# Bank outputs of two filtered convolutions added in place onto a seed

## What was changed

In the third stage X itself is the seed: VectorE adds bank 1 with the bias to the odd and the even pixels of X, then the other banks. The y ring, the copy on ScalarE and the addition on GpSimd go. In the fourth stage, for the second convolution, ScalarE writes the seed A x + t to the y ring instead of copying bank 1, VectorE adds the banks to it, and the scaling pass on ScalarE and one of the two passes of `add_x` go. Its scale is multiplied into the weights beforehand: a matmul of ones with a diagonal of the scales lays them out along the free axis, and VectorE multiplies the weights by it. The first convolution keeps its form. `part_stats` and `add_x` come one block after their block, no longer two.

```diff
 masked_conv
-                def add_x(q):
-                    pool.wait_ge(s_e, 4 * q + 4)
-                    pool.tensor_tensor(xrows(q), y[:, q % 2], xrows(q), ALU.add).then_inc(s_x, 1)
...
-                lo(0)
-                lo(1)
                 for q in range(NQ):
-                    if q + 2 < NQ:
-                        lo(q + 2)
-                    add_x(q)
+                    lo(q)
...
-                def first(q):
-                    act.wait_ge(s_m, 4 * q + 1)
-                    if q >= 2:
-                        act.wait_ge(s_x, q - 1)
-                    act.activation(yp[q % 2][:, :, 1], bank[4 * (q % 2) + 1][:, 0:PROD], ACT.Identity, bias=bsum[:])\
-                        .then_inc(s_s1, 1)
...
-                    e, o_ = yp[q % 2][:, :, 0], yp[q % 2][:, :, 1]
-                    dve.wait_ge(s_s1, q + 1)
+                    e, o_ = (xrows(q).rearrange("p (k e) -> p k e", e=2)[:, :, i] for i in range(2))
+                    dve.wait_ge(s_m, 4 * q + 1)
+                    dve.scalar_tensor_tensor(o_, ps[1], bsum[:], o_, ALU.add, ALU.add).then_inc(s_e, 1)
+                    dve.scalar_tensor_tensor(e, ps[1], bsum[:], e, ALU.add, ALU.add).then_inc(s_e, 1)
                     dve.wait_ge(s_m, 4 * q + 2)
-                    dve.tensor_tensor(e, ps[2], o_, ALU.add).then_inc(s_e, 1)
+                    dve.wait_ge(s_e, 6 * q + 1)
                     dve.scalar_tensor_tensor(o_, ps[2], -1.0, o_, ALU.mult, ALU.add).then_inc(s_e, 1)
+                    dve.wait_ge(s_e, 6 * q + 2)
+                    dve.tensor_tensor(e, ps[2], e, ALU.add).then_inc(s_e, 1)
                     dve.wait_ge(s_m, 4 * q + 3)
-                    dve.wait_ge(s_e, 4 * q + 1)
+                    dve.wait_ge(s_e, 6 * q + 4)
                     dve.tensor_tensor(e, ps[0], e, ALU.add).then_inc(s_e, 1)
...
-                    if q >= 2:
-                        part_stats(q - 2)
+                    if q:
+                        part_stats(q - 1)
...
                     if q >= 2:
-                        pe.wait_ge(s_s1, q - 1)
-                        pe.wait_ge(s_e, 4 * (q - 1))
+                        pe.wait_ge(s_e, 6 * (q - 1))
 conv_pair
                 def first(q):
-                    act.wait_ge(s_m, 4 * q + 1)
                     if q >= 2 and block_of(q - 2)[1]:
-                        act.wait_ge(s_f, 2 * nth(q - 2) + 2)
-                    act.activation(yp[q % 2][:, :, 1], bank[4 * (q % 2) + 1][:, 0:PROD], ACT.Copy).then_inc(s_s1, 1)
+                        act.wait_ge(s_f, nth(q - 2) + 1)
+                    n, i, b = block_of(q)
+                    if i:
+                        act.activation(y[:, q % 2], xrows(n, b), ACT.Identity, bias=tb[:, n:n + 1], scale=A[:, n:n + 1])\
+                            .then_inc(s_s1, 1)
+                    else:
+                        act.wait_ge(s_m, 4 * q + 1)
+                        act.activation(yp[q % 2][:, :, 1], bank[4 * (q % 2) + 1][:, 0:PROD], ACT.Copy).then_inc(s_s1, 1)
...
-                    act.wait_ge(s_e, 4 * q + 4)
-                    if i:
-                        act.activation(y[:, q % 2], y[:, q % 2], ACT.Identity, bias=tb[:, n:n + 1], scale=sv[:, 1:2])\
-                            .then_inc(s_sc, 1)
-                    else:
+                    if not i:
+                        act.wait_ge(s_e, formed(q) + 4)
...
+                dve.tensor_scalar(diag[:], diag[:], sv[:, 1:2], None, ALU.mult).then_inc(s_dg, 1)
...
+                    if block_of(q)[1]:
+                        dve.wait_ge(s_m, 4 * q + 1)
+                        dve.tensor_tensor(o_, ps[1], o_, ALU.add).then_inc(s_e, 1)
+                        dve.tensor_tensor(e, ps[1], e, ALU.add).then_inc(s_e, 1)
+                        dve.wait_ge(s_m, 4 * q + 2)
+                        dve.wait_ge(s_e, e0 + 1)
+                        dve.scalar_tensor_tensor(o_, ps[2], -1.0, o_, ALU.mult, ALU.add).then_inc(s_e, 1)
+                        dve.wait_ge(s_e, e0 + 2)
+                        dve.tensor_tensor(e, ps[2], e, ALU.add).then_inc(s_e, 1)
...
-                    dve.wait_ge(s_sc, nth(q) + 1)
-                    dve.scalar_tensor_tensor(y[:, q % 2], xrows(n, b), A[:, n:n + 1], y[:, q % 2], ALU.mult, ALU.add)\
-                        .then_inc(s_f, 1)
-                    dve.wait_ge(s_f, 2 * nth(q) + 1)
+                    dve.wait_ge(s_e, formed(q + 1))
                     dve.scalar_tensor_tensor(xrows(n, b), y[:, q % 2], 0.0, xrows(n, b), ALU.max, ALU.add).then_inc(s_f, 1)
...
+                dve.wait_ge(s_sr, 1)
+                dve.tensor_tensor(raw[1], raw[1], bank[6][:, 0:C].unsqueeze(1).to_broadcast([C, 9, C]), ALU.mult)\
+                    .then_inc(s_ws, 1)
+                dve.wait_ge(s_ws, 1)
                 split_points(dve, raw[1], raw[0].rearrange("p k c -> p (k c)"), u[1][0], u[1][1], s_u, SPLIT_STEPS)
...
-                    if q >= 2 and block_of(q - 2)[1]:
-                        add_x(q - 2)
+                        if block_of(q - 1)[1]:
+                            add_x(q - 1)
...
+                pe.matmul(bank[6][:, 0:C], ones[:], diag[:], start=True, stop=True).then_inc(s_sr, 1)
```

More of the change, by code:

```diff
@@ L725, in masked_conv @@
         v = sb("conv_v_ring", [C, 3, 2, 4, VLEN], F32R)
-        y = sb("conv_y_ring", [C, 2, PART])
         stats = sb("part_stats", [C, 2 * NRB, 6])
@@ L730, in masked_conv @@
         s_pt, s_hi, s_lo = sem("conv_points_ready"), sem("conv_points_hi_ready"), sem("conv_points_lo_ready")
-        s_m, s_s1, s_e, s_x = sem("conv_products_ready"), sem("conv_first_product_copied"), sem("conv_outputs_formed"), sem("conv_x_added")
-        yp = [y[:, i].rearrange("p (k e) -> p k e", e=2) for i in range(2)]
+        s_m, s_e = sem("conv_products_ready"), sem("conv_outputs_added")
         def xrows(q):
@@ L803, in _ @@
                 hi(1)
-                act.wait_ge(s_wr, 4)
                 for q in range(NQ):
                     n, b = divmod(q, NRB)
-                    first(q)
                     if q + 2 < NQ:
@@ L843, in outputs @@
                     ps = [bank[4 * (q % 2) + j][:, 0:PROD] for j in range(4)]
-                    e, o_ = yp[q % 2][:, :, 0], yp[q % 2][:, :, 1]
-                    dve.wait_ge(s_s1, q + 1)
+                    e, o_ = (xrows(q).rearrange("p (k e) -> p k e", e=2)[:, :, i] for i in range(2))
+                    dve.wait_ge(s_m, 4 * q + 1)
+                    dve.scalar_tensor_tensor(o_, ps[1], bsum[:], o_, ALU.add, ALU.add).then_inc(s_e, 1)
+                    dve.scalar_tensor_tensor(e, ps[1], bsum[:], e, ALU.add, ALU.add).then_inc(s_e, 1)
                     dve.wait_ge(s_m, 4 * q + 2)
-                    dve.tensor_tensor(e, ps[2], o_, ALU.add).then_inc(s_e, 1)
+                    dve.wait_ge(s_e, 6 * q + 1)
                     dve.scalar_tensor_tensor(o_, ps[2], -1.0, o_, ALU.mult, ALU.add).then_inc(s_e, 1)
+                    dve.wait_ge(s_e, 6 * q + 2)
+                    dve.tensor_tensor(e, ps[2], e, ALU.add).then_inc(s_e, 1)
                     dve.wait_ge(s_m, 4 * q + 3)
-                    dve.wait_ge(s_e, 4 * q + 1)
+                    dve.wait_ge(s_e, 6 * q + 4)
                     dve.tensor_tensor(e, ps[0], e, ALU.add).then_inc(s_e, 1)
                 def last_output(q):
-                    o_ = yp[q % 2][:, :, 1]
+                    o_ = xrows(q).rearrange("p (k e) -> p k e", e=2)[:, :, 1]
                     dve.wait_ge(s_m, 4 * q + 4)
-                    dve.wait_ge(s_e, 4 * q + 3)
+                    dve.wait_ge(s_e, 6 * q + 5)
                     dve.scalar_tensor_tensor(o_, bank[4 * (q % 2) + 3][:, 0:PROD], -1.0, o_, ALU.mult, ALU.add)\
@@ L861, in part_stats @@
                     n, b = divmod(q, NRB)
-                    dve.wait_ge(s_x, q + 1)
+                    dve.wait_ge(s_e, 6 * q + 6)
                     for h in range(2):
@@ L878, in _ @@
                     outputs(q)
-                    if q >= 2:
-                        part_stats(q - 2)
+                    if q:
+                        part_stats(q - 1)
                 last_output(NQ - 1)
-                part_stats(NQ - 2)
                 part_stats(NQ - 1)
@@ L912, in conv_pair @@
         root, tmp = sb("root", [C, 2]), sb("tmp", [C, 2])
+        ones, diag = sb("ones_square", [C, C]), sb("scale_diagonal", [C, C])
         u = [[sb(f"u{i}_{k}", [C, 12, C], F32R) for k in ("hi", "lo")] for i in (1, 2)]
@@ L922, in conv_pair @@
         s_m, s_s1, s_e = sem("products_ready"), sem("first_product_copied"), sem("outputs_formed")
-        s_mid, s_sc, s_f, s_st = sem("mid_ready"), sem("output_scaled"), sem("x_added"), sem("stored")
+        s_mid, s_f, s_st = sem("mid_ready"), sem("x_added"), sem("stored")
+        s_dg, s_sr, s_ws = sem("scale_diagonal_ready"), sem("scale_row_product"), sem("second_weights_scaled")
         o = out.rearrange("n c h w -> n c (h w)")
@@ L940, in xrows, with formed @@
             return X[:, n * HW + b * PART:n * HW + (b + 1) * PART]
```

(35 more changed lines are left out.)

## The program it belongs to

```python
# third layer: masked 3x3 convolution plus masked 1x1, plus bias
def _L2_conv_ref(x, w3, w1, b, p):
    m3 = (j - i) % p == 0
    out = conv3x3(x, w3 * m3)
    out = out + einsum('oi,bihw->bohw', w1 * ~m3, x)
    return out + b.sum(axis=1)[None, :, None, None]

# fourth layer: two 3x3 convolutions with batch norm, and its own residual
def _L3_conv_ref(x, ...):
    residual = x
    out = relu(_bn(conv3x3(x, w1), gamma1, beta1, mean1, var1))
    out = _bn(conv3x3(out, w2), gamma2, beta2, mean2, var2)
    return relu(out + residual)

x = x + _L0_conv_ref(_gn(x), ...)          # _gn: group norm, 32 groups
x = x + _L1_conv_ref(_gn(x), ...)
x = x + _L2_conv_ref(_gn(x), w3, w1, b, 4)
x = x + _L3_conv_ref(_gn(x), ...)
```

## Baseline

| | before |
|---|---|
| time, median of 3 (lowest to highest) | 3900.28 us (3899.26 to 3907.92) |
| profiled execution: its time / its span | 3898.74 us / 3897.0 us |
| busy PE (matmul) | 3509.7 us, 90% |
| busy DVE | 2500.8 us, 64% |
| busy ACT | 2177.0 us, 56% |
| busy POOL | 1837.3 us, 47% |

### Profiler output for the unedited kernel

How to read it: one execution, slowest core, us unless ns; L and a number is a source line. 1 busy time by engine, 2 the same in 40 slices (tenths; PEclk the granted TensorE clock), 3 DMA queues, 4 the chain that set the end, 5 groups by cost and what they waited for, 6 DMA issues and landing times. The chain is left out here.

```text
span 3897.0 us, 106851 instructions
## 1 busy us (share of the span) xinstructions
PE 3509.7 (90%) x30516; PEld 2922.8 (75%) x30516; DVE 2500.8 (64%) x6153; ACT 2177.0 (56%) x5985; POOL 1837.3 (47%) x2998
## 2 busy tenths in 40 slices
PE   6989898888889898969999999999999968779998
PEld 3555555555555555559999999999999967779888
DVE  4868687777868686853333333333333389989998
ACT  4878787887878787844443333333333334345554
POOL 2747374655647474720003333333334457756665
PEclk9999999999999999989999999999999979989999
DMA  6232222223131323211110000000012100000000
GB/s 214 63 96 71 88 78 90 76 63 97 53 111 51 110 56 103 64 65 48 48 49 0 0 0 0 0 0 0 0 33 64 43 10 1 1 19 28 34 34 34
DMA packets 202728, 194.25 MB, mean 50 GB/s; under 512 B 35728, under 2 KB 190992, under 8 KB 199312
## 3 DMA queue, kind: packets, MB, share of 16 engines
q1 hardware_dynamic: 171024, 177.08, 14.6%
q10 hardware_dynamic: 31360, 12.87, 1.2%
HBM read 123.24 MB, written 66.58 MB: 49 GB/s over the span
## 5 line engine op out<-in xcount | busy, mean ns | idle before, releaser
L196 PE MATMUL bank<-h,w_hh 128*128 128x128 f32 x8032 | 933.8, 275 | 0.0
L196 PEld LDWEIGHTS bank<-h,w_hh 128*128 128x128 f32 x8032 | 917.1, 192 | 0.0
L1567 ACT ACTIVATE Pr<-bank,nmx 128x256 f32<-128x256 f32 x1568 | 721.0, 472 | 191.5 <-DVE nmx L1666 187.9
L241 ACT ACTIVATE h<-bank,bg 128x128 f32<-128x128 f32 x1008 | 370.0, 367 | 818.7 <-PE bank L196 818.6
L1504 POOL TENSOR_TENSOR Pr<-Pr,rden 128x512 f32<-128x512 f32 (+1 forms) x784 | 660.5, 853 | 182.6 <-DVE rden L1726 135.8
L1666 DVE TENSOR_REDUCE nmx<-bank 128x1 f32<-128x256 f32 x1568 | 553.8, 414 | 96.5 <-PE bank L1829 92.5
L1494 POOL COPY kg<-kT 128x64 f32 x1568 | 303.1, 237 | 535.0 <-DMA row<-ix 299.6
L287 DVE SCALAR_TENSOR_TENSOR inp<-bank,b_in,tz 128x256 f32<-128x256 f32 x196 | 85.8, 479 | 697.5 <-ACT tz L224 697.5
L260 POOL CAST h_hi<-h 128x512 fp32r<-128x512 f32 x196 | 119.7, 611 | 685.6 <-ACT h L241 685.6
L1829 PE MATMUL bank<-kg,qT 32*128 32x256 f32 x3136 | 410.3, 440 | 31.1 <-POOL kg L1494 22.3
L1576 ACT ACTIVATE PT<-bank 128x512 f32<-128x512 f32 x784 | 428.1, 609 | 15.9 <-PE bank L1842 15.7
(11 more groups left out here) (253 smaller groups left out, 6600.1 us busy)
## 6 DMA issues: line engine op xcount, KB each, us to landing
v_rows<-v_padded SPq DMA_DIRECT2D x168, 232.0 KB, 3.3
vg<-v_windows SPq DMA_DIRECT2D x1176, 32.0 KB, 2.1
first_gates<-gate_sums SPq DMA_DIRECT2D x28, 512.0 KB, 2.6
gate_sums<-first_gates SPq DMA_DIRECT2D x28, 512.0 KB, 3.6
v_padded<-vpad SPq DMA_DIRECT2D x56, 232.0 KB, 2.3
X<-in_x SPq DMA_DIRECT2D x8, 1568.0 KB, 15.1
vg<-v_windows ACTq DMA_DIRECT2D x392, 32.0 KB, 2.2
x_backup<-X SPq DMA_DIRECT2D x8, 1568.0 KB, 6.0
```

What stands on the lines that cost most here:

```text
L196: ins = pe.matmul(bank[m][:, tt * COLS:(tt + 1) * COLS], w_hh[:, k, m * 128:(m + 1) * 128], prev[:, k, :], start=False, stop=(k == NH - 1) ...
L241: act.activation(h[:, 2 * q + tt, m, :], bank[m][:, tt * COLS:(tt + 1) * COLS], ACT.Tanh, bias=bg[:, 0, m:m + 1]).then_inc(s_h, 1)
L1567: act.activation(Pr[:, par, j, :], bank[j][:, 0:KEYS], ACT.Exp, bias=nmx[:, par, j:j + 1], accum_out=den[:, par, j:j + 1])\
```

## Forecast, written ahead of the run

VectorE, blocked by GpSimd in SBUF, was taken to bound the third stage. Blocks 45 us and tail 2, fourth-stage blocks 22 and tail 3, minus 1.5 for scaling weights, together 70 us less: 3830 us, range 3806 to 3860.

## On the chip

Faster: a run takes 1.7% less time than it did.

The changed kernel takes 3832.47 us (median of 4 runs, 3830.05 to 3842.81) against 3900.13 us (median of 4, 3899.26 to 3907.92). The ratio is 0.9827, 95% interval [0.9805, 0.985]: 1.7% faster, 67.7 us by the medians.

What follows compares the result with a forecast made beforehand.

Steps and rivals of the forecast that it cites:

- What bounds the third stage: Third stage: VectorE is the limit, busy 39.82 of 40 us, its subtractions and GpSimd's addition to X blocking each other in SBUF.
- How much blocking the addition causes: Third stage: removing GpSimd's addition takes off 2.5 us of blocking a block; two added bank additions cost 1.1 us.
- The block that results: Third stage: 6.7 us a block instead of 8.1, nearly TensorE's floor of 6.6 us; 45 us less on 32 blocks.
- The tail of the stage: End of the third stage: GpSimd's last addition goes, 2 us less.
- The fourth stage: Second convolution: removing VectorE's pass from GpSimd's pair of subtractions saves 0.7 us on each of 32 blocks, 22 us.
- The tail: End of the fourth stage: two or three passes of about 1 us go, 3 us less.
- the start, where the weights are scaled: Start of the fourth stage: scaling the weights costs about 1.5 us.
- The way to end slower: GpSimd's low parts still block, third stage's additions add 35 us, fourth stage gives nothing: 3935 us; chance of slower 0.02.

## Afterwards

### Why the prediction was right in the sum, and where its steps missed

The time was forecast at 3830 us, as 70 us less; it is 3832.47, 67.7 us less by the medians, and the two stages of the profiled executions together are 70.1 us shorter. The steps:

- **What bounds the third stage.** Said: VectorE, because its subtractions, whose two operands lie in SBUF, are stretched by GpSimd's addition to X. That the change takes this addition away is the main cause of the outcome, and it holds: with the addition and the waits for it left out of the kernel before, the third stage went from 276.6 to 227.4 us, all of the change's gain there (228.5). With a scratch addition that nobody waits for put back into the changed kernel, the stage got 37 us longer again and one subtraction rose from 614 to 1792 ns; with a fill of 2249 ns in its place, which keeps GpSimd busy 39.33 of 40 us but reads nothing, the stage got 1.6 us longer.
- **How much blocking the addition causes.** Said: 2.5 us a block, all of it the addition's, which was taken to start together with the subtractions, when the last bank is taken. The two subtractions got 0.88 and 1.53 us shorter, 2.4 together, but this step missed in its cause: in an ordinary block (without the closing statistics of an image) the addition started 1.4 us after the last bank, behind the low parts (GpSimd's own subtractions for the matmuls), and it held only the second subtraction, 1.53 us. The first was held by the low parts; it stayed at 1758 ns with the addition left out. It fell to 862 in the change because, as the start times show, the two new bank passes move the subtractions from 2.69 to 3.95 us after the start of the low parts, when these are nearly through. So 0.88 us of the two added passes (1.2 us) went into time in which VectorE had stood still. That 2.5 us off and 1.1 us on came out near the measured block is therefore luck in part.
- **The block that results.** Said: 6.7 us, with TensorE's floor at 6.6 us from its busy time for a matmul. TensorE's floor is lower, 6.34 us from counting matmuls in a stretch where it is busy throughout (227 in 40 us), and ordinary blocks came to 6.38 us. The forecast had 45 us for the blocks, and 47.8 were measured. The tail of the stage gave 1.6 us (2 forecast); its beginning cost 1.3 us that were not in the sum: the last bank of the first block now has the two added passes, 1.2 us, ahead of it.
- **The fourth stage.** Said: VectorE's own work is unchanged in the second convolution, but the pass X*A + y, which the change removes, falls into GpSimd's pair of low parts and makes it longer, and the next points wait for the pair, 0.7 us a block, 22 us. This holds, and the points stand behind VectorE's last pass over X, which ended 0.84 us after the pair. The pair went from 4.96 to 4.22 us, the block of the second convolution from 7.96 to 7.27 us, the blocks together 20.2 us shorter. With the pass kept in the kernel before and only one of its operands taken from PSUM, the fourth stage got 20.9 us shorter, which isolates it; with order and hand-over put back into the changed kernel, it kept all but 3.3 us of the gain. The tail gave 2.9 us (3 forecast), and the start, where the weights are scaled, cost 1.1 us (1.5 forecast).
- **The way to end slower.** Said: the low parts alone keep blocking, and the added passes come on top, 35 us more. Half of it exists: the low parts do hold the first subtraction. But they hold it only if it comes early, and longer work ahead of it on VectorE took that wait up instead of adding to it.

Luck has a part in the sum as well: the errors of its terms run both ways (2.8 us more in the blocks of the third stage, 1.3 us lost at its beginning, 1.8 us less in the blocks of the fourth) and nearly cancel.

### What to carry to other kernels

When VectorE looks full, compare the duration of one shape in different places before counting it as work: here 448 elements took 614 or 2139 ns depending on what GpSimd did, and 1.5 us in each of 32 blocks is what the third stage gained (48.1 us). That GpSimd is idle for part of the time does not make its passes that read SBUF free; moving the sum of such a pass into passes that read one operand from PSUM cost VectorE two more instructions a block and still let the block fall from 8.03 to 6.38 us. Where such passes cannot go away, place VectorE's work with PSUM operands beside them and the work with two SBUF operands behind them, as the change did here with its two added bank passes.

### What was not expected of the hardware

A pass of VectorE with two SBUF operands also holds GpSimd: between two low parts that GpSimd issues back to back, a pass of 1.02 us came in and the pair took 4.93 to 4.96 us instead of 4.22. With one of that pass's operands in PSUM, at the same place, the pair took 4.21 us. The Trainium skill, page "SBUF — State Buffer", section "SBUF: two separate sides", says that the side which starts first has the shared port pair for its whole instruction; both directions agree with that here, a subtraction ending 0.5 us after the GpSimd pass ahead of it, and a second low part that ends 0.74 us late behind VectorE's pass.

It does not look as if only passes with two SBUF operands were held. In the block of the kernel before that closes an image, VectorE copies two elements a partition from SBUF to SBUF, one operand, while the low parts run:

```profile
3233.41 1.36 DVE L1222 COPY mv<-mv 128x2 f32<-128x2 f32 x1
```

```profile
3230.55 4.19 POOL L752 TENSOR_TENSOR conv_v_ring<-conv_points,conv_v_ring 128x896 fp32r<-128x896 f32 x2 [1.61 <-ACT conv_v_ring L788]
```

The low parts end at 3234.74 and the copy at 3234.77. So it is for the first seven images, 1.35 to 1.37 us each; the copy of the last image, with GpSimd idle, takes 0.17 us. No run took the low parts away, so this cause is read from the start times alone.
